# Delta rule: grouped key loads, a run of spare products ahead of the recurrence, and one spare 512-column product in every chunk

## The edit

Three things change in `delta_rule`. The keys are loaded for four tiles at once, with one DMA per head instead of one per head and tile, and SyncE's list of the opening is put in another order, with the load of the first group of systems ahead of the second group's store. After the opening's work, and once 40 of the 60 steps of VectorE's solve are done, TensorE runs 12 products of 512 columns (`warm`) ahead of the first `values`. In every chunk TensorE waits for both of VectorE's additions of u and then runs one product of 512 columns (`filler`), identity times keys, ahead of the state's products. It writes a bank of PSUM whose content has been read by then; no result of `warm` or `filler` is used.

```diff
--- before.py
+++ after.py
@@ -1422,7 +1422,6 @@
     NG = NI // G
     BH = B * MH
     NSYS = NC * G * BH
-    APARTS = 4
     STEPS = range(1, CH - 1)
     q, k, nkb = (lay.ch[:, j] for j in range(3))
     delta_flat = lay.delta[:].rearrange("p b t -> p (b t)")
@@ -1431,7 +1430,7 @@
     def tiles_of(flat, s):
         return flat[:, s * BH * P:(s + 1) * BH * P].rearrange("p (b h t) -> p b h t", b=B, h=MH)
 
-    apart_k = [tiles_of(delta_flat, s) for s in range(APARTS)]
+    apart_k = delta_flat.rearrange("p (h b i t) -> p i b h t", h=MH, b=B, i=G)
     apart_q, at = [tiles_of(ms_flat, s) for s in (0, 1)], [tiles_of(ms_flat, s) for s in (2, 3)]
     products = [kept.spare[:, s * 256:(s + 1) * 256] for s in range(4)]
     nts = [sb(f"nts{s}", [P, G, BH, CH]) for s in (0, 1)]
@@ -1450,7 +1449,7 @@
     U_AT, W_AT = 0, 3
 
     made, zeroed = sem("made"), sem("zeroed")
-    apart_k_loaded = [sem(f"apart_k_loaded{s}") for s in range(APARTS)]
+    apart_k_loaded = sem("apart_k_loaded")
     apart_q_loaded, bd_loaded, nt_stored, sys_loaded = (
         [sem(f"{n}{s}") for s in (0, 1)] for n in ("apart_q_loaded", "bd_loaded", "nt_stored", "sys_loaded"))
     nt_done, nt_kept, at_done, at_made = (sem(n) for n in ("nt_done", "nt_kept", "at_done", "at_made"))
@@ -1460,6 +1459,8 @@
     ws_done, ui_made, s_done, state_made, o_done, o_kept = (
         sem(n) for n in ("ws_done", "ui_made", "s_done", "state_made", "o_done", "o_kept"))
     MASKS = 10
+    st_like = lay.ch[:, 1, 0, 0:512]
+    WARM, WARM_AT = 12, 40
 
     def tokens(i):
         return slice(i * P, (i + 1) * P)
@@ -1490,20 +1491,20 @@
     with space.block() as block:
         @block.sync
         def _(sp):
-            def load_apart(i, into, of, loaded):
+            def load_apart_k(g):
+
+                sp.wait_ge(nt_done, BEGUN + G * g)
                 for h in range(MH):
                     rows = slice(h * MD, (h + 1) * MD)
-                    sp.dma_start(into[rows, :, h, :], of[rows, :, tokens(i)]).then_inc(loaded, 16)
-
-            def load_apart_k(i):
-                if i >= APARTS:
-                    sp.wait_ge(nt_done, BEGUN + i - APARTS + 1)
-                load_apart(i, apart_k[i % APARTS], nkb, apart_k_loaded[i % APARTS])
+                    target = delta_flat[rows, h * B * G * P:(h + 1) * B * G * P].rearrange("p (b t) -> p b t", b=B)
+                    sp.dma_start(target, nkb[rows, :, g * G * P:(g + 1) * G * P]).then_inc(apart_k_loaded, 16)
 
             def load_apart_q(i):
                 if i >= 2:
                     sp.wait_ge(at_done, BEGUN + i - 1)
-                load_apart(i, apart_q[i % 2], q, apart_q_loaded[i % 2])
+                for h in range(MH):
+                    rows = slice(h * MD, (h + 1) * MD)
+                    sp.dma_start(apart_q[i % 2][rows, :, h, :], q[rows, :, tokens(i)]).then_inc(apart_q_loaded[i % 2], 16)
 
             def store_nt(g):
                 sp.wait_ge(nt_kept, BEGUN + G * (g + 1))
@@ -1532,21 +1533,20 @@
                     sp.dma_start(bd[i % 2][group_of(c), :, group_of(c)], source).then_inc(bd_loaded[i % 2], 16)
 
             sp.wait_ge(zeroed, BEGUN + 3)
-            for i in range(APARTS):
-                load_apart_k(i)
+            load_apart_k(0)
             for g in range(NG):
-                for i in range(G * (g + 1), min(G * (g + 2), NI)):
-                    load_apart_k(i)
                 store_nt(g)
-                if g > 0:
-                    load_sys(g - 1)
-                if g == 1:
+                if g + 1 < NG:
+                    load_apart_k(g + 1)
+                if g == 0:
                     load_apart_q(0)
                     load_apart_q(1)
-                if g == 2:
-                    store_xt(0)
-                    load_bd(0)
-                    load_bd(1)
+                if g < 2:
+                    load_sys(g)
+            store_xt(0)
+            load_bd(0)
+            load_bd(1)
+            load_sys(2)
             for i in range(2, NI):
                 if i == 4:
                     load_sys(3)
@@ -1598,11 +1598,11 @@
                     last.then_inc(done, 1)
 
             def systems(i):
-                pe.wait_ge(apart_k_loaded[i % APARTS], BEGUN + 16 * MH * (i // APARTS + 1))
+                pe.wait_ge(apart_k_loaded, BEGUN + 16 * MH * (i // G + 1))
                 if i >= 2:
                     pe.wait_ge(nt_kept, BEGUN + i - 1)
                 for b in range(B):
-                    couple(compact[i % 2][:, b], i, b, apart_k[i % APARTS], nt_done)
+                    couple(compact[i % 2][:, b], i, b, apart_k[:, i % G], nt_done)
 
             def prepare(i):
 
@@ -1633,6 +1633,10 @@
                                          tile_position=(0, h * MD))
                 last.then_inc(uw_done, 1)
 
+            def filler():
+
+                pe.matmul(ps_w[0][:].rearrange("p a c -> p (a c)"), kept.ident[:], st_like, start=True, stop=True)
+
             def chunk(i, c):
                 s, rows, n = i % 2, group_of(c), NC * i + c
                 if c == 0:
@@ -1645,6 +1649,8 @@
                     pe.wait_ge(o_kept, BEGUN + i)
                 for b in range(B):
                     pe.matmul(ps_o[:, 0, b, rows], state[:, b, :], q[:, b, chunk_of(i, c)], start=c == 0 and b == 0, stop=False)
+                pe.wait_ge(ui_made, BEGUN + B * n + B)
+                filler()
                 for b in range(B):
                     pe.wait_ge(ui_made, BEGUN + B * n + b + 1)
                     pe.matmul(ps_s[b][:, 0, :], k_tok[s][rows, b, :], ui[s][rows, b, :], start=n == 0, stop=True, skip_group_check=True,
@@ -1660,9 +1666,16 @@
                                          tile_position=(0, h * MD))
                 last.then_inc(o_done, 1)
 
+            def warm(times):
+
+                for j in range(times):
+                    pe.matmul(ps_w[0][:].rearrange("p a c -> p (a c)"), kept.ident[:], delta_flat[:, 0:512], start=True, stop=True)
+
             for i in range(NI):
                 systems(i)
             prepare(0)
+            pe.wait_ge(solve_chain, BEGUN + WARM_AT)
+            warm(WARM)
             values(0)
             for i in range(NI):
                 chunk(i, 0)
```

## The program it belongs to

```python
attn = -jnp.einsum('bhncd,bhned->bhnce', kbc, kc) * strict_lower
for i in range(1, chunk):                      # triangular inverse, row by row
    upd = jnp.einsum('...j,...ji->...i', attn[..., i, :], attn[..., :, :i])
    attn = attn.at[..., i, :i].add(upd)
attn = attn + jnp.eye(chunk, dtype=q.dtype)
u = attn @ vc
w = attn @ kbc

def step(S, x):                                # one chunk of 32 tokens, 64 in sequence
    qi, ki, ui, wi = x
    a_loc = jnp.einsum('bhcd,bhed->bhce', qi, ki) * incl_lower
    ui = ui - wi @ S
    oi = qi @ S + a_loc @ ui
    S = S + jnp.einsum('bhcd,bhcv->bhdv', ki, ui)
    return (S, oi)
S, o = jax.lax.scan(step, S0, xs)
```

## Baseline

| quantity | value |
|---|---|
| median of 3 runs | 3322.47 us (3297.5 to 3341.12) |
| profiled execution, its own time | 3315.63 us |
| span of its profile | 3313.9 us |
| mean granted clock of TensorE over the span | 0.834 |
| PE busy | 2536.0 us (77%) |
| DVE busy | 2057.6 us (62%) |
| POOL busy | 1484.9 us (45%) |
| ACT busy | 952.5 us (29%) |
| first of the 40 slices (82.85 us each) | PE busy 6 tenths, granted clock 9 tenths |
| the 28th to 30th slice, in the recurrence | PE busy 9 tenths, granted clock 5 tenths |

### Profiler output for the unedited kernel

How to read it: one execution, slowest core, us unless ns; L and a number is a source line. 1 busy time by engine, 2 the same in 40 slices (tenths; PEclk the granted TensorE clock), 3 DMA queues, 4 the chain that set the end, 5 groups by cost and what they waited for, 6 DMA issues and landing times. The chain is left out here.

```text
span 3313.9 us, 37244 instructions
## 1 busy us (share of the span) xinstructions
PE 2536.0 (77%) x10915; PEld 1397.9 (42%) x10915; DVE 2057.6 (62%) x2700; ACT 952.5 (29%) x1494; POOL 1484.9 (45%) x954
## 2 busy tenths in 40 slices
PE   6439999999999999999999669439997978340730
PEld 5214444444444444444444443128885433130630
DVE  3478887887889878887788235532223748741323
ACT  2314444343444434433333222211110014110420
POOL 1036787877788677877676410228000000005012
PEclk9859999999999999999999779755555989655975
DMA  1100000000000000000000210031000000030111
GB/s 49 31 7 1 1 1 2 1 1 1 1 4 29 1 1 1 1 1 1 1 1 9 75 42 0 3 83 26 20 20 5 0 8 0 0 83 29 45 32 40
DMA packets 109701, 54.38 MB, mean 16 GB/s; under 512 B 50225, under 2 KB 105199, under 8 KB 109551
## 3 DMA queue, kind: packets, MB, share of 16 engines
q1 hardware_dynamic: 96975, 43.52, 5.0%
q10 hardware_dynamic: 10528, 4.74, 0.6%
q0 software_dynamic: 2048, 4.20, 0.4%
HBM read 27.12 MB, written 20.97 MB: 15 GB/s over the span
## 5 line engine op out<-in xcount | busy, mean ns | idle before, releaser
L781 DVE TENSOR_REDUCE attention_heads_m_parts<-attention_heads_ps_mp 128x2 f32<-128x1024 f32 x512 | 624.4, 1220 | 254.7 <-PE attention_heads_ps_mp L613 251.8
L730 ACT ACTIVATE attention_heads_probs<-attention_heads_ps_s 128x1024 f32<-128x1024 f32 x512 | 523.9, 1024 | 820.9 <-PE attention_heads_ps_s L631 815.3
L642 PE MATMUL attention_heads_ps_o<-attention_heads_probs,attention_heads_v 128*64 128x512 f32 x2048 | 509.3, 619 | 0.0
L630 PE MATMUL attention_heads_ps_s<-attention_heads_qhh,attention_heads_khl 128*128 128x512 f32 x1024 | 463.9, 453 | 0.5 <-ACT attention_heads_probs L730 0.5
L631 PE MATMUL attention_heads_ps_s<-attention_heads_qlm,attention_heads_kh 128*128 128x512 f32 x1024 | 411.6, 402 | 0.0
L888 POOL TENSOR_TENSOR attention_heads_sum_p<-attention_heads_sum_p,attention_heads_probs 128x1024 f32<-128x1024 f32 x128 | 355.9, 2780 | 13.0 <-ACT attention_heads_probs L730 1.1
L613 PE MATMUL attention_heads_ps_mp<-attention_heads_khl,attention_heads_qhh 64*128 64x512 f32 x512 | 260.1, 508 | 80.5 <-DVE attention_heads_m_parts L781 78.5
L796 DVE TENSOR_TENSOR attention_heads_sum_d<-attention_heads_sum_d,attention_heads_probs 128x1024 f32<-128x1024 f32 x128 | 286.6, 2239 | 1.6
L902 POOL TENSOR_TENSOR attention_heads_pool_tmp<-attention_heads_o_n,keep_o 128x1280 f32<-128x1280 f32 x58 | 137.6, 2372 | 333.6 <-DVE attention_heads_o_n L814 333.6
L613 PEld LDWEIGHTS attention_heads_ps_mp<-attention_heads_khl,attention_heads_qhh 64*128 64x128 f32 x512 | 95.7, 187 | 419.6 <-DVE attention_heads_m_parts L781 297.5
L613 PE MATMUL attention_heads_ps_mp<-attention_heads_kh,attention_heads_qhh 64*128 64x512 f32 x512 | 259.9, 508 | 0.0
(11 more groups left out here) (350 smaller groups left out, 4015.4 us busy)
## 6 DMA issues: line engine op xcount, KB each, us to landing
zo_dram<-big SPq DMA_DIRECT2D x8, 640.0 KB, 3.2
attention_output_zo_in<-zo_dram SPq DMA_DIRECT2D x16, 320.0 KB, 2.9
attention_heads_qlm<-attention_heads_m_rows SPq DMA_DIRECT2D x256, 0.5 KB
xs_dram<-route_tokens_zeros SPq DMA_DIRECT2D x1, 2560.0 KB
experts_x_in<-xs_dram SPq DMA_DIRECT2D x40, 64.0 KB, 1.8
ys_dram<-experts_y SPq DMA_DIRECT2D x40, 64.0 KB, 1.6
memory_attention_x_in<-L_attn_out_dram SPq DMA_DIRECT2D x16, 128.0 KB, 2.1
x_dram<-attention_inputs_x_n SPq DMA_DIRECT2D x16, 128.0 KB, 1.8
```

Source lines behind the costliest of these rows:

```text
L630: pe.matmul(ps_s[:, t % 2, a, :], khl[head.s][:, keys], qhh[:, block(qb)], start=True, stop=False)
L642: last = pe.matmul(ps_o[a * DH:(a + 1) * DH, :], v[head.s][:, 2 * j + a, :], probs[:, j, a, :], start=j == 0, stop=j == STEPS - 1)
L730: act.activation(probs[:, j], ps_s[:, t % 2], ACT.Exp).then_inc(exp_done, 1)
L781: dve.tensor_reduce(m_parts[:, q, 2 * half:2 * half + 2], ps_mp[:], AX.X, ALU.max).then_inc(mp_free, 1)
```

## On the chip

New time over old: 1.0169, so slower.

The change made the kernel slower: 3366.19 us median (3347.12 to 3368.35, 4 runs) against 3309.98 us (3297.44 to 3341.12, 4 runs) for the kernel before; the ratio is 1.0169 with a 95% interval of 1.0121 to 1.0217. The forecast was 3234 us, with a range of 3195 to 3325 us.

A forecast was written before the change was run, and what follows sets the result against it. The prediction took the recurrence to keep TensorE occupied throughout at a granted clock of 0.50. From 3322 us it took 13 for the opening and 75 for the recurrence, about 3234 us, range 3195 to 3325 us.

The forecast's parts named there:

- The opening: Delta rule's opening: four loads per group and a fetch moved forward, estimated about 16 us earlier; gain about 13 us.
- The price of the filler: Recurrence, each chunk: the filler stands between u and the state's products, on the path.
- The 75 us: Recurrence: gain taken from a higher TensorE clock, after allowing for stretches at the lower clock.
- that the clock would mostly hold: Recurrence: the filler can buy a higher clock than 0.50, with lower stretches above all around values.
- the first slice of the page: Profile page: clock nine tenths with PE busy six tenths, taken to mean that full occupancy isn't needed.
- The rival: Around values: products only 32 columns wide were expected to bring stretches at the lower clock; no separate chance given.
- The other side: Recurrence: the clock stays at 0.50 as before with PE always busy; slower by over 2% had chance 0.13.

## Review

### Why the prediction was wrong

**The main cause.** The spare product of 512 columns in each chunk lies on the chain from u to the new state, and the higher clock that it was to buy was lost again in 14 of the 16 tiles. Without it the recurrence took 307.6 us, with it 370.2 us; these 62.6 us are more than the 56.2 us by which the kernel became slower, since the new opening gave back 19.8 us. One tile at the steady state took 23.94 us (2430.26 to 2454.20) instead of 19.6 us. Two of its four chunks ran at a granted clock of 0.50 and took 5.0 us each instead of the 3.16 us of before. The two others, at 1.00 all or nearly all the time, took 3.25 and 3.63 us, so even there the filler and the wait ahead of it used up what the clock gave.

**The opening: right in kind, too small.** The prediction gave the earlier fetch of the first systems 13 us. The opening became 19.8 us shorter: the four-tile loads and the new order of the DMA list together brought the fetch 19 us closer to the stage's start, and the 12 spare products ahead of the recurrence were done in time.

**The price of the filler.** It stands on the path, as the prediction said. From its start to the state's product it took 1.06 us at a granted clock of 1.00 (2435.45 to 2436.51) and 1.98 us at 0.50 (2442.89 to 2444.87).

**What a full clock is worth.** The 75 us that the prediction's sum takes off for the recurrence are the author's estimate, and no run shows them. What the runs showed: with VectorE's mask work for the next tile (`expand`) moved behind the third chunk, a chunk took 2.70 us and a tile 15.22 us at a granted clock of 1.00, 4.4 us less than the 19.6 us of before, and by an estimate 16 such tiles would save some 70 us. The one recurrence that was at 1.00 throughout, with two more spare products in each `values`, took 267.6 us, 45.2 us less than before.

**The step that failed: that the clock would mostly hold.** The prediction took the first slice of the page, busy six tenths at a clock of nine tenths, as a sign that the filler would do, and expected stretches at the lower clock above all around `values`. The same page had slices of the recurrence busy nine tenths at a clock of five tenths, so the mean occupancy was no sign of the clock. It also did not show where TensorE would stand still. At full speed TensorE is ready sooner (its w products take 0.63 us instead of 1.06 us), and the third chunk of each tile then waits 0.75 us for VectorE, which has 1.28 us of `expand` (its mask work for the next tile) ahead of the addition of u in its list. In 14 tiles the clock fell at or just behind that chunk; in the steady tiles it stayed at 0.50 for about 17 us, and its mean was 0.64 over the steady part of the recurrence. The trace of the kernel before already had `expand` at the same place:

```profile
2415.84 1.06 PE L1642 MATMUL delta_rule_ps_w<-delta_rule_state,delta_rule_w 128*32 128x128 f32 x4
...
2416.12 1.28 DVE L1729 TENSOR_TENSOR ms<-delta_rule_ps_a,delta_rule_causal 128x512 f32<-128x512 f32 x2
...
2418.97 3.62 PE L1628 MATMUL delta_rule_ps_t<-delta_rule_b_tok,delta_rule_bd 128*128 128x32 f32 x16
```

A TensorE at half speed (granted clock 0.50 from 2414 to 2420 us) was not held up by it: this third chunk took 3.13 us (2415.84 to 2418.97), no longer than the others. But the same trace also showed the wait that comes with full speed. The clock rose to 1.00 three times in the recurrence of the kernel before, for the first time in its first tile; each time the third chunk then waited 0.55 us behind `expand` (to 2237.47, 2377.47 and 2517.45 us), and the clock was back at 0.50 at about the end of that wait (means of 0.74, 0.71 and 0.69 over the microsecond in which it ended, 0.50 over the next). The state's product of the third chunk of the first tile, and the windows around it:

```profile
2237.47 1.22 PE L1650 MATMUL delta_rule_ps_s<-delta_rule_ui,delta_rule_k_tok 32*128 32x128 f32 x4 [0.55 <-DVE delta_rule_ui L1738]
```

```profile
2236.00:2238.00 2.00, 1.45 (x10) 1.15 (x9) 1.59 (x4) 0.00 (x0) 1.84 (x3) 0.87 0.00 0
2238.00:2240.00 2.00, 2.00 (x11) 1.78 (x9) 0.58 (x2) 0.00 (x0) 1.77 (x3) 0.50 0.03 8
```

**What shows it.** Moving `expand` behind the third chunk, with nothing else changed, took the ratio to the kernel before from 1.0169 to 0.9714. In the one execution of it that was traced the clock lay at 0.50 for the first 90 us and then held at 1.00 to the end of the recurrence. With two spare products in `values` besides, it was at 1.00 over the whole recurrence. The rival, that the narrow products of `values` (32 columns each) let it fall, is not the main cause: they were the same in the run with `expand` moved alone. They may have a part, since the two spare products placed among them raised the mean clock from 0.64 to 0.80 with `expand` left in place, though the clock still fell in seven tiles behind the wait. The wait is not the whole cause either: with the filler taken out and `expand` moved, the clock fell back from its short rises though no chunk had waited behind `expand`, its mean was 0.53 over 100 us, and the recurrence took 303.4 us.

**The other side as the prediction described it** was a clock that stays at 0.50. It did not stay there: the clock was at 1.00 at the start of the recurrence, fell 14 times and rose again after 13 of these falls, with a mean of 0.64. By these runs that other side would have been slower still: the chunks at half speed took 1.84 us more (5.00 instead of 3.16 us). Where the clock stayed at 0.50 with the filler, as it did for 90 us of the run with `expand` moved, a tile took 27.6 us, and by an estimate 16 of them would take some 129 us more than the 312.8 us of before.

### What to carry to other kernels

Work that is added to keep TensorE's clock up has a price where it lies on the chain, here 1.06 us a chunk and 1.98 us while the clock is down, so it pays only if the clock holds most of the time. With the filler a tile took 15.2 us at full clock and 27.6 us at half, against 19.6 us before; by an estimate from these three, some two thirds of the tiles must run at full clock to break even. Before adding it, look for the places where a faster TensorE will wait for another engine, and free these first: here the order of two entries in VectorE's list was worth 1.0169 against 0.9714. Judge the clock in windows shorter than the loop's period, as a mean of 0.64 hid 17 of a tile's 24 us at 0.50.

### What the runs showed of the hardware

TensorE's records show it busy 99% of the time in the recurrence of the kernel without the filler, and yet the granted clock was 0.52 over 100 us (2300 to 2400); there, a TensorE that was busy by the profile did not get the higher level. The same instructions can run at either level: in one execution of the kernel with `expand` moved, the stream with its fillers ran at 0.50 for 90 us (2212 to 2302) and then, from the window from 2302 to 2304 us on (0.82), at 1.00 for the rest of the recurrence. What decides on a single wait stayed open. In the changed kernel the wait of 0.75 us in the third chunk left the clock at 1.00 in the first tile and went with its fall in the 14 after it. The wait of 0.90 us ahead of the first chunk (to 2217.61 us) left it at 1.00 there, in each of the four windows of 1 us from 2216 to 2220 us, and one of 0.91 us at the same place (to 2210.80 us) went with its fall in the run with `expand` moved, where the windows of 1 us from 2209 to 2212 us show 1.00, 0.77 and 0.50.
